# Attention and y turned by DMA transposes instead of TensorE, with a new order of products

### What is the reference?

```python
x = x + xattn(layernorm(x), ctx, Wq, bq, Wk, bk)
x = x + ffn(layernorm(x), W_up, W_down, W_gate, W_expert)

def xattn(logits, features, Wq, bq, Wk, bk):
    query = einsum('bnc,dc->bnd', features, Wq) + bq     # d = 128
    key = einsum('bnc,dc->bnd', features, Wk) + bk
    attention = softmax(einsum('bnd,bmd->bnm', query, key), axis=-1)
    return einsum('bln,bmn->blm', logits, attention)

def ffn(x, W_up, W_down, W_gate, W_expert):
    routing_weights, _ = top_k(einsum('bsd,ed->bse', x, W_gate), 2)
    shared = einsum('bsd,od->bso', relu(einsum('bsd,od->bso', x, W_up)), W_down)
    rw = softmax(routing_weights, axis=-1)
    return shared + sum(rw, axis=-1, keepdims=True) * einsum('bsd,do->bso', x, W_expert)
```

### Which lines change?

Attention is scaled and split into its high and low part before it is turned; both parts lie side by side in one 128x1024 float16 tile, which one DMA transpose from the SyncE queue (256 KB) turns. The same is done with y. The identity matrix, the TensorE transposes and the PSUM banks that they used are gone, and the eight banks are now four low and four high ones. Most tiles of a batch are doubled, so two batches can be in flight. Mixes 0 and 1 both come first; from there the order is up, energies, gates, expert, down of one batch and the mix of a later one, unrolled by hand. The normalisation of y moves from VectorE to ScalarE, the subtraction of the mean of x goes to GpSimd (a shift added to x in place), weights are split by other engines, and outputs are stored tile by tile from the tile `base`.

```diff
+        attn = sb("attn", [P, KT, 2 * D], PART)
+        attnT = [sb(f"attnT{i}", [P, 2 * KT, D], PART) for i in range(2)]
...
+        y_hl = sb("y_hl", [P, LT, 2 * D], PART)
+        yT = [sb(f"yT{i}", [P, 2 * KT, L], PART) for i in range(2)]
...
+        big = [bank(f"big{i}") for i in range(8)]
...
+            def load_xT(b):
+                if b >= 1:
+                    sp.wait_ge(xT_split, b * 2)
+                sp.dma_start(xT_sb[:], xT[b]).then_inc(xT_in, 16)
+
+            def turn_attn(b):
+                if b >= 2:
+                    sp.wait_ge(mix_ready, (b - 1) * LT)
+                for m in range(KT):
+                    sp.wait_ge(attn_split, b * KT + m + 1)
+                    sp.dma_start_transpose(attnT[b % 2][:, :, m * P:(m + 1) * P], attn[:, m, :]).then_inc(attnT_in[b % 2], 16)
+
+            def turn_y(b):
+                if b >= 2:
+                    sp.wait_ge(expert_ready, (b - 1) * LT)
+                for t in range(LT):
+                    sp.wait_ge(y_split, b * LT + t + 1)
+                    sp.dma_start_transpose(yT[b % 2][:, :, t * P:(t + 1) * P], y_hl[:, t, :]).then_inc(yT_in[b % 2], 16)
...
+            load_xT(0)
+            load_x(0)
+            load_ctx(2)
+            turn_attn(0)
+            load_xT(1)
+            turn_attn(1)
+            turn_y(0)
+            load_xT(2)
+            load_x(2)
+            load_ctx(3)
+            turn_y(1)
+            turn_attn(2)
+            store(0)
...
-            def turn(n, src):
-
-                for k in range(KT):
-                    mm = pe.transpose(turned[n % 2][:, k * P:(k + 1) * P], src[:, k * P:(k + 1) * P], identity[:])
-                mm.then_inc(turned_ready, 1)
-
-            def turn_attn(b, tiles, first=False):
-                for m in tiles:
-                    if m >= 2 or not first:
-
-                        pe.wait_ge(turned_split, b * (KT + LT) + m - 1)
-                    pe.wait_ge(attn_ready, b * KT + m + 1)
-                    turn(m, attn[:, m, :])
-
-            def turn_y(b, t):
-                pe.wait_ge(turned_split, b * (KT + LT) + KT + t - 1)
-                pe.wait_ge(y_ready, b * LT + t + 1)
-                turn(KT + t, y[:, t, :])
-
-            def mix_product(t, cols):
...
+            def mix(b):
+                pe.wait_ge(attnT_in[b % 2], (b // 2 + 1) * KT * 16)
+                pe.wait_ge(xT_split, b * 2 + 2)
+                a, hi, lo = attnT[b % 2], xT_hi[b % 2], xT_lo[b % 2]
+                for t in range(LT):
+                    if b == 0:
+                        pe.wait_ge(qk_split, 6 if t < 2 else 4)
+                    if b == 1:
+                        pe.wait_ge(x2_ready, t + 1)
+                    if b == 2 and t < 2:
+                        pe.wait_ge(qk_split, 8)
+                    if b >= 2:
+                        pe.wait_ge(base_ready, (b - 2) * LT + t + 1)
+                    rows = slice(t * P, t * P + P)
+                    product(low(t)[:], lambda k: hi[:, k, rows], lambda k: lo[:, k, rows],
+                            lambda k: a[:, k, :], lambda k: a[:, KT + k, :], KT).then_inc(mix_ready, 1)
+
...
+            def up(b):
+                if b == 0:
+                    pe.wait_ge(wup_split, KT)
+                pe.wait_ge(yT_in[b % 2], (b // 2 + 1) * LT * 16)
+                yb = yT[b % 2]
...
+                for t in range(LT):
+                    low_free(b, t)
+                    if t == LT - 1:
+                        pe.wait_ge(logits_ready, b + 1)
...
+            keep_warm(9)
             project_first()
-            keep_warm(turned[0], 4)
+            keep_warm(4)
             energies_first()
-            keep_warm(turned[1], 6)
-            pe.wait_ge(identity_ready, 2)
-            turn_attn(0, (0,), first=True)
-            keep_warm(small[0], 6)
-
-            pe.wait_ge(turned_split, 1)
-            pe.wait_ge(xT_split, 2)
-            for t in range(LT):
-                pe.wait_ge(exp_ready, t + 1)
-                mix_product(t, slice(0, P))
-                if t == 0:
-                    turn_attn(0, (1,), first=True)
-            turn_attn(0, (2,), first=True)
-            pe.wait_ge(turned_split, 2)
-            for t in range(LT):
-                mix_product(t, slice(P, 2 * P))
-                if t == 0:
-                    turn_attn(0, (3,), first=True)
-
-            def body(b, first, last):
-                mix(b, 0, first)
-                mix(b, 1, first)
-                mix(b, 2, first)
-                if first:
-                    project(1, (0,))
-                turn_y(b, 0)
-                mix(b, 3, first)
-                if first:
-                    project(1, (1,))
-                turn_y(b, 1)
-                expert(b, 0, first, last)
...
+            def attn_high(b, m):
+                act.wait_ge(row_scale_ready, b * KT + m + 1)
+                if b >= 1:
+                    act.wait_ge(attnT_in[(b - 1) % 2], ((b - 1) // 2 + 1) * KT * 16)
+                nc.scalar.mul(attn[:, m, 0:D], ex[:, m, :], row_scale[:, b, m:m + 1]).then_inc(attn_hi_ready, 1)
+
...
+            def norm(b, t):
+                n = b * LT + t
+                act.wait_ge(shift2_ready, n + 1)
+                if n >= 2:
+                    act.wait_ge(y_split, n - 1)
+                nc.scalar.activation(y[:, t % 2, :], x2[b % 2][:, t, :], ACT.Identity, bias=shift2[:, b, t:t + 1],
+                                     scale=rstd2[:, b, t:t + 1]).then_inc(y_ready, 1)
+                act.wait_ge(y_ready, n + 1)
+                if b >= 1:
+                    act.wait_ge(yT_in[(b - 1) % 2], ((b - 1) // 2 + 1) * LT * 16)
+                nc.scalar.copy(y_hl[:, t, 0:D], y[:, t % 2, :]).then_inc(y_hi_ready, 1)
...
+            xT_high(1, halves)
+            norm(0, 0)
+            weight_high(wup_in, wup_hi[:], w_sb[0][:], wup_hi_ready)
+            norm(0, 1)
+            weight_high(wexp_in, wexp_hi[:], w_sb[1][:], wexp_hi_ready)
+            norm(0, 2)
+            act.wait_ge(wgate_in, 16)
+            nc.scalar.mul(wgate[:], wgate[:], W_SCALE).then_inc(wgate_hi_ready, 1)
+            act.wait_ge(wgate_hi_ready, 1)
+            nc.scalar.copy(wgate_hl[:, :, 0, :], wgate[:]).then_inc(wgate_hi_ready, 1)
+            norm(0, 3)
+            act.wait_ge(wup_split, KT)
+            act.dma_start(w_sb[0][:], WdownT).then_inc(wdown_in, 16)
+            norm(1, 0)
+            norm(1, 1)
+            for b in range(B):
                 relu_high(b, 0)
...
+            def attn_low(b, m):
+                dve.wait_ge(attn_hi_ready, b * KT + m + 1)
+                nc.vector.scalar_tensor_tensor(out=attn[:, m, D:2 * D], in0=ex[:, m, :], scalar=row_scale[:, b, m:m + 1],
+                                               in1=attn[:, m, 0:D], op0=ALU.mult, op1=ALU.subtract).then_inc(attn_split, 1)
+
...
+            def y_low(b, t):
+                dve.wait_ge(y_hi_ready, b * LT + t + 1)
+                nc.vector.tensor_tensor(y_hl[:, t, D:2 * D], y[:, t % 2, :], y_hl[:, t, 0:D],
+                                        ALU.subtract).then_inc(y_split, 1)
...
+            softmax(0)
+            qk_low(1)
+            statistics1(0)
+            qk_low(2)
+            softmax(1)
+            residual(0, 0)
+            residual(0, 1)
+            statistics1(1)
+            residual(0, 2)
+            y_low(0, 0)
+            y_low(0, 1)
+            residual(0, 3)
+            y_low(0, 2)
+            y_low(0, 3)
+            residual(1, 0)
+            residual(1, 1)
+            residual(1, 2)
+            residual(1, 3)
+            y_low(1, 0)
+            y_low(1, 1)
+            for b in range(B):
                 relu_low(b, 0)
-                if not last:
+                if b < B - 1 and b >= 1:
+                    y_low(b + 1, 0)
+                    y_low(b + 1, 1)
+                if b == 0:
+                    weight_low(wexp_hi_ready, wexp_lo, w_sb[1], wexp_hi, wexp_split)
+                relu_low(b, 1)
+                if b < B - 1:
+                    y_low(b + 1, 2)
+                relu_low(b, 2)
+                if b < B - 1:
+                    y_low(b + 1, 3)
+                relu_low(b, 3)
+                if b + 2 < B:
+                    softmax(b + 2)
+                gate_top(b)
+                if b == 0:
+                    weight_low(wdown_hi_ready, wdown_lo, w_sb[0], wdown_hi, wdown_split)
+                gate_route(b)
+                add_expert(b, 0)
+                add_expert(b, 1)
+                add_expert(b, 2)
+                if b + 2 < B:
+                    statistics1(b + 2)
...
+            def shift_x(b):
+                pool.wait_ge(rstd1_ready, b + 1)
+                nc.gpsimd.tensor_tensor(shift1[:, b, :], neg_mean1[:, b, :], rstd1[:, b, :], ALU.mult).then_inc(shift1_ready, 1)
+                pool.wait_ge(shift1_ready, b + 1)
+                for t in range(LT):
```

(259 more changed lines are left out.)

669 lines of the change are left out of this document (243 added, 426 removed).

### What does the profiler show before the change?

The page is one execution under the profiler, slowest core; times in us unless marked ns, Lnnn a source line. Parts: engine busy times, 40 slices in busy tenths (PEclk is TensorE's granted clock), DMA queues, the critical chain, the costliest instruction groups (busy, mean ns, idle before and its releaser), DMA issues.

```text
span 226.8 us, 3437 instructions
## 1 busy us (share of the span) xinstructions
PE 215.5 (95%) x1254; PEld 111.2 (49%) x1254; DVE 151.8 (67%) x391; ACT 85.0 (37%) x157; POOL 54.1 (24%) x49
## 2 busy tenths in 40 slices
PE   7979999399999999999999999999999999999994
PEld 2338954144445545544445545544445545544443
DVE  3467699998854479984855479984855479762422
ACT  3278965083366212315366212315366102212100
POOL 2160691715440012500440012500440012100000
PEclk9999999969999999999999999999999999999999
DMA  6998000600022040600022040400000040000022
GB/s 188 381 423 352 1 1 14 266 1 3 0 84 101 1 186 12 257 13 0 0 82 103 0 185 12 173 0 0 0 0 0 13 175 0 4 0 0 0 93 95
DMA packets 3756, 18.27 MB, mean 81 GB/s; under 512 B 672, under 2 KB 928, under 8 KB 1952
## 3 DMA queue, kind: packets, MB, share of 16 engines
q1 hardware_dynamic: 3312, 14.96, 17.6%
q10 hardware_dynamic: 432, 3.15, 3.4%
HBM read 13.91 MB, written 4.19 MB: 80 GB/s over the span
## 4 chain that ended last, share of the span: by engine, by line
PE 79%; DVE 9%; DMA 4%; POOL 4%; ACT 2%; issue 1%; SPq 1%; ACTq 0%
PE big L241 22%; PE big L242 22%; PE big L243 22%; PE turned L296 5%; DMA xT_sb<-in_xT 4%; DVE y L654 3%; PE small L241 2%; PE small L243 2%; PE small L242 2%; DVE stats L620 1%; POOL wexp_lo L815 1%; POOL ctx_lo L810 1%; POOL rstd L830 1%; DVE attnT_lo L609 1%; ACT attn L473 1%
## 5 line engine op out<-in xcount | busy, mean ns | idle before, releaser
L830 POOL TENSOR_TENSOR rstd<-var,minus_half 128x1 f32<-128x1 f32 x16 | 10.8, 672 | 75.3 <-DVE var L650 75.3
L241 PE MATMUL big<-attnT_hi,xT_hi 128*128 128x512 f16 (+2 forms) x96 | 28.2, 308 | 0.1
L242 PE MATMUL big<-attnT_lo,xT_hi 128*128 128x512 f16 (+2 forms) x96 | 28.1, 308 | 0.0
L243 PE MATMUL big<-attnT_hi,xT_lo 128*128 128x512 f16 (+2 forms) x96 | 28.1, 308 | 0.0
L485 ACT ACTIVATE yT_hi<-turned 128x512 f16<-128x512 f32 x16 | 9.5, 595 | 44.7 <-PE turned L296 44.7
L243 PE MATMUL big<-yT_hi,wup_lo 128*128 128x512 f16 x64 | 24.3, 379 | 0.0
L242 PE MATMUL big<-yT_lo,wup_hi 128*128 128x512 f16 x64 | 24.3, 379 | 0.0
L241 PE MATMUL big<-yT_hi,wup_hi 128*128 128x512 f16 x64 | 24.3, 379 | 0.0
L242 PE MATMUL big<-wdown_lo,hT_hi 128*128 128x512 f16 (+1 forms) x64 | 23.8, 373 | 0.0
L243 PE MATMUL big<-wdown_hi,hT_lo 128*128 128x512 f16 (+1 forms) x64 | 23.8, 373 | 0.0
L241 PE MATMUL big<-wdown_hi,hT_hi 128*128 128x512 f16 (+1 forms) x64 | 23.8, 373 | 0.0
(11 more groups left out here) (125 smaller groups left out, 402.2 us busy)
## 6 DMA issues: line engine op xcount, KB each, us to landing
x_sb<-in_x SPq DMA_DIRECT2D x4, 1024.0 KB, 4.8
xT_sb<-in_xT SPq DMA_DIRECT2D x4, 1024.0 KB, 5.4
out<-out_sb ACTq DMA_DIRECT2D x3, 1024.0 KB, 3.9
ctx_sb<-in_ctxT SPq DMA_DIRECT2D x4, 512.0 KB, 4.4
wexp<-in_Wexpert SPq DMA_DIRECT2D x1, 1024.0 KB, 7.9
wup<-in_WupT SPq DMA_DIRECT2D x1, 1024.0 KB, 10.5
wdown<-in_WdownT SPq DMA_DIRECT2D x1, 1024.0 KB, 12.5
out<-out_sb SPq DMA_DIRECT2D x3, 256.0 KB, 2.5
```

The source lines that it names most:

```text
L241: pe.matmul(bank_out, lhs_hi(k), rhs_hi(k), start=(k == 0), stop=False)
L242: pe.matmul(bank_out, lhs_hi(k), rhs_lo(k), start=False, stop=False)
L243: mm = pe.matmul(bank_out, lhs_lo(k), rhs_hi(k), start=False, stop=(k == n - 1))
L830: nc.gpsimd.tensor_tensor(rstd2[:, t:t + 1], var2[:, t:t + 1], minus_half[:, 0:1], ALU.pow).then_inc(rstd2_ready, 1)
```

### What were the times without the change?

| | |
|---|---|
| measured, median of 3 | 228.82 us |
| span of the profiled execution | 226.8 us |
| PE (TensorE matmul) busy | 215.5 us, 95% |
| DVE (VectorE) busy | 151.8 us, 67% |
| ACT (ScalarE) busy | 85.0 us, 37% |
| POOL (GpSimd) busy | 54.1 us, 24% |
| DMA | 18.27 MB, mean 81 GB/s |
| chain that ended last | PE 79%, DVE 9%, DMA 4%, POOL 4%, ACT 2% |

### What happened to the run time?

The edit cost 4.0% of the run time.

The changed kernel takes 238.76 us (median of four, 237.39 to 239.13); the kernel before took 229.31 us beside it. The ratio is 1.040, with a 95% interval of 1.035 to 1.045: slower by 9.4 us. The profiled execution was measured at 239.13 us, with a span of 237.3 us. Some executions of a kernel come out over 1.5% above its fastest one; medians here are of all executions, ratios leave those slow ones out.

What follows compares the result with a forecast made beforehand. TensorE was taken to bound the kernel: four rounds of 47.6 us (190.4), plus 17 at the start, 4 in later waits and 3.5 behind the last product, gave a 215 us span; 2 more made 217 us, range 208 to 232.

Steps and rivals of the forecast that it cites:

- The saving: TensorE in a steady round: without its turns a round falls from 51.1 to 47.6 us, a sure 14 us over four.
- 17 us lost at the start: TensorE before the pipeline is full: 17 us lost, with early projections, energies and both mixes filling only part.
- 4 us in later waits: TensorE after the start: 4 us of waits, as the last expert tile waits for logits VectorE computes behind a softmax.
- 24 us as the loss of the kernel before: Start of the kernel before: batch 0 ends near 75.2 us and costs 24 us more than a round.
- the pieces of the chain: Before the first up: residual, GpSimd power, two ScalarE passes, low half and transpose, not completely overlapped; no separate size.
- The strongest way to the other side: Before the first up: twelve serial DMA transposes of 5 us take 60 us, kernel near 240 us; slower given 0.13.

### Why was the prediction wrong?

**The main cause: GpSimd's queue in front of the first up.** The kernel became slower because its start became longer than its rounds became shorter. TensorE lost 43.5 of its first 104 us to waits, warm-up and products at half clock, where the kernel before lost 19.4 us: 24 us more, against 14 saved. The longest single wait was 8.7 us for GpSimd, in front of the first up (the first product of y and W_up). In one in-order queue GpSimd had to add a shift to x of batch 1 (6.3 us), scale W_up (4 x 1.49 us) and compute its low half (4 x 1.36 us) before the first up could start, and between them it had to compute a power that the normalisation of y needed. With the low half of W_up moved to VectorE alone the kernel took 235.9 us; with the shift alone moved behind that work, 238.6 us; with both (the shift then behind the powers of y), 231.0 us instead of 238.8, a ratio to the kernel before of 1.010 instead of 1.040. So the order and amount of GpSimd's work there made about 7 of the 9.4 us by which the change is slower.

**The saving was right.** The prediction said that taking the transposes off TensorE makes a round 3.5 us shorter, 14 us in all. Behind 104 us the profile has 129.6 us of products and a window of 129.6 us without a gap. With the kernel before at 51.1 us a round, four rounds held 204.4 us of work; the changed kernel has 60.5 and 129.6, together 190.1.

**The term that failed: 17 us lost at the start and 4 us in later waits.** The prediction put these 21 us on top of the four shorter rounds. They measured 43.5 us, 22.5 more, and the span came out at 237.3 instead of 215 us. By pieces: 20.0 us until the mix of batch 0 starts at 33.0 (13 of the 33 us are useful work); 4.0 us in front of the mix of batch 1; 8.8 us in front of the first up; 4.7 us in front of the projection of batch 3; and 5.9 us because the products behind these waits ran slower. The prediction took 24 us as the loss of the kernel before and expected less; those 24 us are batch 0 beyond a round and hold about 5 us of products, so the loss to compare with was 19.4 us. It knew the pieces of the chain, and wrote that GpSimd also splits weights, but put no price on it. The profile before had one: there GpSimd took 1.28 us for the low half of a 128x512 tile, so eight passes for W_up and four for x were 15 us in one queue.

**The first mix starts later too, and no run took that back.** The prediction wrote that nothing overlaps the first four attention transposes completely, without a price. In the kernel before the first mix (x times attention) starts at 17.6 us, in slices of 128 columns as soon as one attention tile is turned, and 12.4 us are lost by then. In the changed kernel it waits for four whole transposes, behind the projections of two more batches that wait 5.2 us for GpSimd, and starts at 33.0 us with 20.0 us lost. That is 7.6 of the 24 us. The fourth attention tile was ready at 23.2 us and its transpose landed at 32.9; with 384 KB more to transpose it landed at 35.0, and the mix started at 35.1 us. So here the transposes do hold TensorE. Two 1 MB weight loads, issued at 22.9 and 23.2 us, landed at 28.4 and 31.3 and shared the DMA engines with them; that these made the transposes slow was not isolated. The profile shows only 0.4 us of waiting for them, because TensorE was done with its own work ahead of the mix just then, at 32.5 us. Speeding up one of the two alone would gain at most that 0.4 us; both together were not tried.

**The clock was left out.** Each of the waits of 2.2 to 8.7 us was followed by products 0.43 us apart, the lower of the two levels (1.2 instead of 2.4 GHz), before they came back to 0.216 us: the mix of batch 1 took 12.9 instead of 10.4 us behind a gap of 3.8 us. The granted clock was 0.75 of full from 43.3 to 69.0 us. The kernel before shows the same after its only long wait, 4.0 us, where products behind 45.9 us are 0.43 us apart.

**The strongest way to the other side named the wrong engine for most of the loss.** It said that each DMA transpose may take 5 us, one after another, and that the kernel would end near 240 us. The time was nearly that, for another reason. An attention transpose landed 3.2 us (median) after its issue and a y transpose 3.4 us, and four undisturbed ones were issued in 5.6 us, so they overlap. With 384 KB more to transpose in each of the eight sets, the kernel took 241.0 instead of 238.8 us (ratios 1.045 and 1.040, not resolved), and TensorE had no gap from 110 to 230 us. They do count at the start, where 1 MB loads are in flight: there the third and fourth attention transpose landed 9.3 and 8.8 us after their issue began and set the first mix, and with both GpSimd edits the first up waited 2.3 us for the last y transpose, which landed 6.0 us after its issue began.

The Trainium skill ("Advanced Engine Details and Errata", section X-Bar Transpose (TRN2)) expects 350 to 400 GB/s of such transposes. The trace shows less: four tiles of 256 KB are issued in 5.6 us, at most about 187 GB/s. It was enough here behind the start.

**What the order of work left behind.** A second hold stood in front of the projection of batch 3, 4.5 us on VectorE's base tiles (x plus the weighted expert product), which queued behind the low half of W_down. Moving them ahead, with both GpSimd edits in place, had them ready at 84.6 us but won nothing (232.6 us against 231.0): GpSimd's low half of the context of batch 3 came equally late, and the projection started at 91.28 instead of 91.38 us. With both moved, the kernel took 228.2 us, ratio 0.998 to the kernel before (0.994 to 1.002). So four changes of order and engine take back all 9.4 us, and even so the change as a whole is worth nothing: the 14 us that it saves per launch are still spent in a start that is longer. What a start without these waits would bring was not tried.

### What carries over to other kernels?

Price an in-order helper engine by the sum of everything in its queue ahead of the first wait that TensorE has for it, not by the operation that is wanted; a second engine's work that looks free in a steady round can be the whole start. When two waits end at about the same time the profile names only the later one, so moving that one alone tells little. Where there are only four rounds, the time until the pipeline is full decides over a saving of 7% per round, and here the long gaps were paid a second time, in 5.9 us of products at the lower clock.

### What did the runs show of the hardware?

- GpSimd against VectorE on the same tile. The low half of W_up, 128x512 from float32, took 1.36 us a pass on GpSimd and 0.68 us on VectorE. The Trainium skill ("GPSIMD Engine Reference", section 4.1, Engine selection) says that two-input operations are about twice as slow there and one-input ones roughly at line rate. The first part agrees. The second does not: with one tensor input GpSimd took 1.49 us (scaling W_up) and 1.57 us (shifting x), no faster than with two, where VectorE took 0.55 us for a one-input pass over such a tile in the kernel before.
- VectorE stretched beside GpSimd. One of the four passes for W_down took 2.63 us instead of 0.68, and a product of 8 elements per row took 1.68 instead of 0.17 us, both while GpSimd ran a two-input pass over x transposed of 2.1 to 2.5 us. The rows of the changed kernel (the timelines of VectorE and GpSimd, start us, duration us):

```profile
91.02 4.43 DVE L650 SCALAR_TENSOR_TENSOR wdown_lo<-w_sb,wdown_hi 128x512 f16<-128x512 f32 x4
...
95.77 1.68 DVE L622 SCALAR_TENSOR_TENSOR top_prob<-top_exp,top_inv 128x8 f32<-128x8 f32 x1
```

```profile
92.36 5.07 POOL L733 TENSOR_TENSOR xT_lo<-xT_sb,xT_hi 128x1024 f16<-128x1024 f32 x2 [18.56 <-ACT xT_hi L414]
```

With the four passes for W_down placed wholly beside GpSimd they took 7.18 us together instead of 4.43. The kernel before shows the same, and there it is nearly the whole of TensorE's longest wait: a pass for y took 4.27 us instead of 0.55, beside GpSimd's low half of W_up in one pass of 4.06 us from 40.1 us on.

```profile
40.14 4.27 DVE L654 TENSOR_SCALAR y<-x,mean,rstd 128x512 f32<-128x512 f32 x1
...
44.55 0.63 PE L296 MATMUL turned<-identity,y 128*128 128x128 f32 x4 [3.96 <-DVE y L654]
```

Why VectorE stretches was not isolated here.
